# Graph attention passes of a four-layer GNN kernel: one stage per tick for each pair of edge groups, and fifteen row buffers

**Profile.** The page is one execution under the profiler, slowest core; times in us unless marked ns, Lnnn a source line. Parts: engine busy times, 40 slices in busy tenths (PEclk is TensorE's granted clock), DMA queues, the critical chain, the costliest instruction groups (busy, mean ns, idle before and its releaser), DMA issues.

```text
span 3182.4 us, 33478 instructions
## 1 busy us (share of the span) xinstructions
PE 2224.3 (70%) x10859; PEld 1536.8 (48%) x10859; DVE 1423.6 (45%) x3094; ACT 961.5 (30%) x2148; POOL 1357.3 (43%) x1417
## 2 busy tenths in 40 slices
PE   4899999658887787455666667692443444379998
PEld 3566666447766676342333333362333333246666
DVE  6765553636666565543444444442222222432414
ACT  3522221413332332463434343241221222220302
POOL 3000000466666664356666666156666666300000
PEclk9977778867888887676888888695555555589999
DMA  9378852157777775115666666324444554456361
GB/s 215 122 264 279 295 191 102 53 168 226 229 226 225 224 223 171 36 35 160 204 217 210 189 216 212 121 52 100 116 115 109 125 119 111 133 153 194 115 203 51
DMA packets 518583, 517.97 MB, mean 163 GB/s; under 512 B 153344, under 2 KB 463763, under 8 KB 517227
## 3 DMA queue, kind: packets, MB, share of 16 engines
q1 hardware_dynamic: 310349, 267.63, 27.7%
q0 software_dynamic: 50528, 115.22, 14.4%
q10 hardware_dynamic: 157534, 132.98, 13.3%
HBM read 301.53 MB, written 227.32 MB: 166 GB/s over the span
## 4 chain that ended last, share of the span: by engine, by line
PE 39%; another core or an unknown queue 18%; issue 12%; POOL 11%; DVE 9%; DMA 6%; ACT 5%; ACTq 1%; SPq 0%; POOLq 0%; DVEq 0%
PE ps L1570 9%; POOL arena L1041 9%; PE ps L1464 7%; PE ps L1474 6%; PE ps L1646 5%; ACT arena L1072 3%; DMA ends_gat<-arena 2%; PE ps L1603 2%; PE ps L1613 2%; PE ps L1552 2%; DMA ends_attn<-arena 1%; PE ps L1832 1%; DVE arena L1972 1%; DMA arena<-t_gat,src_i 1%
## 5 line engine op out<-in xcount | busy, mean ns | idle before, releaser
L1072 ACT ACTIVATE arena<-ps 128x774 f32<-128x774 f32 (+8 forms) x689 | 496.5, 729 | 1566.2 <-remote 661.2
L1041 POOL DMA_INDIRECT arena<-t_gat,src_i x784 | 740.9, 945 | 376.7 <-issue 222.0
L1646 PE MATMUL ps<-arena 128*128 128x136 f32 (+2 forms) x2352 | 710.1, 463 | 269.1 <-ACT arena L1072 115.8
L1646 PEld LDWEIGHTS ps<-arena 128*128 128x128 f32 x2352 | 472.8, 267 | 438.3 <-issue 242.4
L1041 POOL DMA_INDIRECT arena<-t_attn,src_i x392 | 375.6, 958 | 213.2 <-issue 111.3
L1570 PE MATMUL ps<-arena 128*128 128x384 bf16 x1850 | 307.1, 330 | 42.0 <-DVE nm L2424 25.6
L1570 PEld LDWEIGHTS ps<-arena 128*128 128x128 bf16 x1850 | 182.6, 99 | 166.2 <-issue 49.4
L2322 DVE TENSOR_TENSOR arena<-arena,ps 128x1536 f32<-128x1536 f32 (+1 forms) x196 | 230.3, 1217 | 56.1 <-ACT arena L1211 34.7
L2306 DVE TENSOR_TENSOR dif<-logit,ps 128x64 f32<-128x64 f32 (+2 forms) x147 | 27.6, 187 | 486.2 <-remote 338.4
L1000 POOL TENSOR_TENSOR arena<-arena,r_L_gnn_gamma 128x512 f32<-128x512 f32 (+1 forms) x7 | 8.1, 1154 | 537.6 <-ACT arena L1282 537.5
L1474 PE MATMUL ps<-arena 128*128 128x100 bf16 x1176 | 224.4, 364 | 9.4 <-DVE arena L2102 9.2
(11 more groups left out here) (321 smaller groups left out, 2837.6 us busy)
## 6 DMA issues: line engine op xcount, KB each, us to landing
ends_gat<-arena ACTq DMA_DIRECT2D x98, 774.0 KB
arena<-adj_hbm SPq DMA_DIRECT2D x90, 640.0 KB, 3.9
same_b<-same_hbm SPq DMA_DIRECT2D x294, 128.0 KB
adj_hbm<-arena SPq DMA_DIRECT2D x9, 3200.0 KB, 11.8
ends_attn<-arena ACTq DMA_DIRECT2D x98, 272.0 KB
ends_gat<-arena ACTq DMA_DIRECT2D x98, 258.0 KB
arena<-edst SPq DMA_DIRECT2D x98, 256.0 KB, 4.4
starts_q<-zrow SPq DMA_DIRECT2D x28, 896.0 KB, 6.8
```

The lines of the kernel that those rows point to most:

```text
L1041: g.indirect_dma_start(out=row_b[:, n % RB, k, 0:row_tab[p].shape[1]], out_offset=None, in_=row_tab[p], in_offset=bass.IndirectOffsetOnAxi ...
L1072: return a.activation(o, i, ACT.Copy)
L1646: i = mm(o, same_f[:, g % RB, k, :], msg[:, g % 4, k * W:(k + 1) * W], start=True, stop=True)
```

**Starting point.**

| what | us |
|---|---|
| median of 3 runs | 3182.61 (3164.11 to 3182.86) |
| the profiled execution | 3184.04 |
| its span in the trace | 3182.4 |
| busy over the span: PE, PE weight load, DVE | 2224.3, 1536.8, 1423.6 |
| busy over the span: ACT, POOL | 961.5, 1357.3 |
| the gathers of both GAT passes on POOL (784 of them) | 740.9 busy |
| gat1: first to last gather issued | 1427.20 to 1987.95 |
| gat2: first to last gather issued | 2159.47 to 2713.79 |

**Reference program.**

```python
def gat_conv(h, src, dst, fc_w, attn_l, attn_r, res_w, bias, heads, out_dim):
    n = h.shape[0]
    feat = (h @ fc_w.T).reshape(n, heads, out_dim)
    el = jnp.einsum('nhd,hd->nh', feat, attn_l)
    er = jnp.einsum('nhd,hd->nh', feat, attn_r)
    e = el[src] + er[dst]
    e = jax.nn.leaky_relu(e, NEG_SLOPE)
    m = jax.ops.segment_max(e, dst, num_segments=n)
    ex = jnp.exp(e - m[dst])
    s = jax.ops.segment_sum(ex, dst, num_segments=n)
    alpha = ex / s[dst]
    msg = alpha[:, :, None] * feat[src]
    out = jax.ops.segment_sum(msg, dst, num_segments=n)
    out = out + (h @ res_w.T).reshape(n, heads, out_dim)
    out = out + bias[None, :, :]
    return out
x = gat_conv(node_feats, src, dst, fc1_w, attn_l1, attn_r1, res1_w, bias1, H1, D)
x = jax.nn.elu(x).reshape(x.shape[0], -1)
x = gat_conv(x, src, dst, fc2_w, attn_l2, attn_r2, res2_w, bias2, H2, D)
```

**Modification.** In the GAT passes the row buffers number 15 instead of 8, each 128 + 3 values wide per row instead of 256; Pool no longer waits for PE's sums, only for the messages of the group 15 back. The logits have three buffers instead of two. The steps of a pair are spread: in tick i, DVE does the logits of pair i, the messages of pair i-3, the differences of pair i-2 and the maxima of pair i-1; PE the sums of pair i-3, the turn of the logits of pair i, the turn of the maxima of pair i-1; ACT the copies out and stores of pair i-4 and the exponentials of pair i-2. The attn pass keeps its order.

```diff
-BEHIND = 7
+GAT_ROWS = 15
...
-    for i in range(-2, NPR + 2):
+    for i in range(-2, NPR + 4):
...
         row_b = place(0, P, RB, GC, 2 * D)
+        row_g = place(0, P, GAT_ROWS, GC, D + H2)
...
-        logit = sb("logit", [P, 2, PB * H1])
+        logit = sb("logit", [P, 3, PB * H1])
...
+        LOGITS = {"attn": 2, "gat1": 3, "gat2": 3}
+
+        def rows_at(p, g):
+
+            return row_b[:, g % RB, :, :] if p == "attn" else row_g[:, g % GAT_ROWS, :, :]
...
                     if p == "attn" and n >= AHEAD:
                         pool.wait_ge(dst_done.sem, dst_done.at(p, n, AHEAD))
-                    elif p != "attn" and n >= BEHIND:
-                        pool.wait_ge(sum_done.sem, sum_done.at(p, n, BEHIND))
                     if n >= RB:
                         pool.wait_ge(rows_in.of(n), rows_in.at(p, n, 1))
-                        pool.wait_ge(msg_done.sem, msg_done.at(p, n, RB))
+                    slots = RB if p == "attn" else GAT_ROWS
+                    if n >= slots:
+                        pool.wait_ge(msg_done.sem, msg_done.at(p, n, slots))
                     for k in range(GC):
                         at = n * GC + k
-                        g.indirect_dma_start(out=row_b[:, n % RB, k, 0:row_tab[p].shape[1]], out_offset=None,
+                        g.indirect_dma_start(out=rows_at(p, n)[:, k, 0:row_tab[p].shape[1]], out_offset=None,
...
# ACT
-                    ticks([(evac, 2, -4), (keep_max, 1, -1), (exps, 1, -1), (evac, 2, -3),
-                           (same_f32, 2, 3), (same_f32, 2, 4), (store_ends, 2, -4), (store_ends, 2, -3)])
+                    ticks([(evac, 2, -8), (evac, 2, -7), (same_f32, 2, -2), (same_f32, 2, -1),
+                           (exps, 1, -2), (keep_max, 1, -1), (store_ends, 2, -8), (store_ends, 2, -7)])
...
# PE
-                    ticks([(logit_t, 1, -1), (sums, 2, -4), (max_t, 1, -1), (sums, 2, -3)])
+                    ticks([(sums, 2, -6), (sums, 2, -5), (logit_t, 1, 0), (max_t, 1, -1)])
...
# DVE
-                ticks([(maxima, 1, -1), (terms, 2, 0), (difs, 1, -1), (terms, 2, 1), (messages, 2, -2), (messages, 2, -1)])
+                if p == "attn":
+                    ticks([(maxima, 1, -1), (terms, 2, 0), (difs, 1, -1), (terms, 2, 1), (messages, 2, -2), (messages, 2, -1)])
+                else:
+                    ticks([(terms, 2, 0), (terms, 2, 1), (messages, 2, -6), (messages, 2, -5), (difs, 1, -2), (maxima, 1, -1)])
```

More of the change, by code:

```diff
@@ L1620, in logit_t @@
                         pe.wait_ge(fwd_done.sem, fwd_done.at(p, i, 1))
-                    nc.tensor.transpose(bank(TURN_BANK[p])[0:kh, 0:P], logit[:, i % 2, 0:kh], ident[:, :])\
+                    nc.tensor.transpose(bank(TURN_BANK[p])[0:kh, 0:P], logit[:, i % LOGITS[p], 0:kh], ident[:, :])\
                         .then_inc(logit_t_done.sem, 1)
@@ L2269, in terms @@
                         er_v = er_c[:, g * GC:(g + 1) * GC, er0:er0 + heads]
-                        tt(z_b[:, :, 0:heads], row_b[:, r, :, D:D + heads], er_v, ALU.add)\
+                        tt(z_b[:, :, 0:heads], rows_at(p, g)[:, :, D:D + heads], er_v, ALU.add)\
                             .then_inc(prod_done.sem, 1)
@@ L2273, in terms @@
                     i = g // 2
[L2274 to L2277, removed]
+                    if i >= LOGITS[p]:
+                        dve.wait_ge(logit_t_done.sem, logit_t_done.at(p, i, LOGITS[p]))
+                        dve.wait_ge(dif_done.sem, dif_done.at(p, i, LOGITS[p]))
+                    l = logit[:, i % LOGITS[p], g % 2 * GC * heads:(g % 2 + 1) * GC * heads]
                     if p == "attn":
@@ L2305, in difs @@
                         dve.wait_ge(exp_done.sem, exp_done.at(p, i, 2))
-                    tt(dif[:, i % 2, 0:kh], logit[:, i % 2, 0:kh], bank(TURN_BANK[p])[:, 256:256 + kh], ALU.subtract)\
+                    tt(dif[:, i % 2, 0:kh], logit[:, i % LOGITS[p], 0:kh], bank(TURN_BANK[p])[:, 256:256 + kh], ALU.subtract)\
                         .then_inc(dif_done.sem, 1)
@@ L2320, in messages @@
                     else:
-                        rows_v = bc(row_b[:, r, :, 0:D].rearrange("p k (h c) -> p k h c", h=1), [P, GC, heads, D])
+                        rows_v = bc(rows_at(p, g)[:, :, 0:D].rearrange("p k (h c) -> p k h c", h=1), [P, GC, heads, D])
                     tt(m[:, :, 0:heads * nc_].rearrange("p k (h c) -> p k h c", h=heads), rows_v, e, ALU.mult).then_inc(msg_done.sem, 1)
```

**Effect.** Slower: a run takes 4.7% more time than it did.

The changed kernel takes 3327.72 us (median of 10 runs, 3315.79 to 3338.87) beside 3181.52 us of the kernel before (median of 10 runs): 4.71% slower, ratio 1.0471 with a 95% interval of 1.0447 to 1.0495. The profiled execution has a span of 3339.9 us, 157.5 us more than the one before.

| stretch | before | after | more |
|---|---|---|---|
| start to first gather of gat1 | 1427.2 | 1426.2 | -1.0 |
| gathers of gat1 | 561.7 | 617.0 | 55.3 |
| from there to the first gather of gat2 | 170.6 | 214.7 | 44.1 |
| gathers of gat2 | 555.3 | 584.9 | 29.6 |
| from there to the end | 467.7 | 497.1 | 29.4 |

What follows compares the result with a forecast made beforehand. It took POOL's row gathers to bound the two GAT loops: 139 us held less 15 us at the ends, about 125 us, less some 40 us lost to ACT's loop, gains about 85 us: 3098 us, range 3040 to 3175.

Steps and rivals of the forecast that it cites:

- 73 and 66 us in which POOL was held: GAT gathers: surplus over about 488 us a pass, read as POOL's waits for sums and messages; freed, about 125 us net.
- A term of the sum: End of each GAT pass: two or three more pairs in flight at the last gather, 5 to 10 us more each.
- 306.8 us of ACT's remote waits in gat2: ACT in gat2 before the change: remote waits read as largely for stores to land.
- picture of a loss: GAT loops: freed gathers lengthen stores' landing, ACT's loop takes 12 us a pair, near 3270 us; slower by over 1%: 0.10.
- worry about ACT's two store buffers: ACT's GAT loop: two store buffers, stores last in the tick, near 10 us a pair; some 40 of 125 us lost.

**Why the prediction was wrong.**

The prediction was 3098 us, faster with a chance of 0.70; the kernel became 4.71% slower (1.0447 to 1.0495), 3327.72 us.

**The main cause.** The change removed POOL's wait for PE's sums, and the kernel needed that wait. Taking it alone from the kernel before made it 3.75% slower (1.0339 to 1.0412); putting it back alone into the changed kernel, with room for eleven groups (POOL starts a group when the sums of the group 11 back are done), brought 4.71% down to 1.05% (1.0065 to 1.0145). With room for nine groups only, the kernel stayed 3.63% slower: in gat1 POOL and DVE's logits then waited for each other tick by tick, and the gathers took 653.5 us. What the wait did, by the traces: while POOL gathers, PE's signals of completion (the semaphores that PE raises) reach the engines that wait for them many microseconds after the last record of the work that raises them, and most of the late ones (over 0.3 us) come in a burst 2 to 4 us after POOL stops. The old wait stopped POOL until such a signal had come.

**POOL's waits were taken for loss.** The prediction measured 73 and 66 us in which POOL was held and expected most of them back, since 392 gathers at 1.25 us need only 488 us. This step failed. The held time, in 24 and 23 stops of some 3 us, was when most of PE's late signals came through. Without the wait POOL ran up to 105 us without a stop, the turned maxima, the turned logits and the sums of PE became known late (in gat2 a median of 14.5 us for late signals, 5.2 us before), DVE made its messages later, and POOL was then held by the 15 buffers: 126.5 and 94.6 us, more than the 71.9 and 65.6 us before. The gathers of a pass took 55.3 and 29.6 us longer.

**A term of the sum was too small.** With 15 buffers POOL is further ahead when its last gather is done, and the consumers were the slow side. From the last gather to the last store of the pass it took 67 us in gat1 and 43 us in gat2, where it had been 21 and 15 us. The prediction allowed 5 to 10 us at each end for this; it was 47 and 28 us more.

**Remote waits were put down to stores.** The prediction read 306.8 us of ACT's remote waits in gat2 as largely waits for stores to land. The times of the semaphores show that PE's sums ended all of them. Its picture of a loss (freed gathers lengthen the landing of stores, a pair takes 12 us, 3270 us in all) came near in size, with 12.4 and 11.5 us a pair, but by luck: stores landed as soon as before (4.79 and 4.65 us in gat1, 3.67 and 3.84 us in gat2). Its worry about ACT's two store buffers was right in part: stores in flight make 27.1% of the chain that ended last in gat1, where they made 1.9%. That copies which were held up together then wait for each other's stores would explain this, but is an argument.

**The new order is not the main cost.** With the gathers replaced by plain loads of as many bytes from the sync engine's queue (other rows, so another output), the changed kernel took 2846.44 us, no signal of PE was late in the GAT passes, and a pair took 8.8 us in gat1 and 6.1 us in gat2. So the loop of copies and stores could have kept up with a POOL that needs 10 us a pair, in gat1 with little to spare for making up a delay. With the old order of the ticks put back and the wait still gone, the kernel was as slow as the change (4.61%): the order neither makes the loss nor repairs it.

The Trainium skill, page "SBUF — State Buffer", section "🔬 SBUF: two separate sides", tells of DVE operations that hold up the descriptors that GpSimd writes, and advises to issue such transfers from the queues of ACT or SP. Here it is PE's signals that come late; in the run with loads from the sync engine's queue none of 466 recorded signals of PE was late in the GAT passes.

**What stays open.** What in a gather holds the signals was not separated: the making of descriptors, POOL's queue, or the scattered reads. How the time follows from the lateness was not shown either: signals more than 10 us late number 4 of 327 in the GAT passes before and 87 of 302 after, 49 of 337 with the wait alone taken from the kernel before, but still 40 of 315 with the wait put back at eleven groups, which lost only 1.05%. Whether the array itself stands or only its signal is held was not shown either. After a stop a turn of logits, a turn of maxima and a sum were signalled within 0.17 us of each other (2472.68 to 2472.85 us), while the eight matmuls of one sum alone have records of 2.09 us; that speaks for finished work whose signals were held, but is an argument. The remaining 1.05% with the wait put back may be the order, the buffers or the room of eleven groups; no run tells these apart.

The Trainium skill, page "TensorE: Matmul & The Clock Gate", section "The cost: per-tile semaphore tail", gives 26.3 ns for each increment that PE has to make in turn; the updates 0.03 to 0.10 us apart after a stop are of that order, which would fit increments that were queued; no run here shows it.

**What to carry to other kernels.**

A wait that holds a producer is not always loss: look at what else happens in the gap that it makes before taking it away, above all if the producer makes gathers on POOL. Where a wait is called remote, look up which semaphore ended it and when the instruction that raises it was recorded; here that turned "late stores" into "late signals of PE". And letting a producer run further ahead pays only if its consumers are faster than it is; otherwise it is held at the last buffer instead, and its lead is what is left to do at the end.

**What the runs showed of the hardware.**

While POOL issued indirect gathers, signals of PE came late, those of DVE and ACT did not: in gat2 of the kernel before (from 2200 us on), 92 of 129 recorded signals of PE by a median of 5.2 us, of DVE and ACT none. In the first 4 us of a stretch of gathers in the GAT passes of that kernel PE's signals came at 0.36 per us and 64 of 70 were in time; from 16 to 24 us they came at 0.12 per us and all 26 were late. They came through in bursts, mostly 2 to 4 us after POOL stopped; the first signal came a median of 1.0 us in gat1 and 2.2 us in gat2 after the last packet of the gathers in that kernel (one case after the change, in gat2: last packet 2555.17 us, first signal 2557.31 us). A pause of 3.7 us after every fifth group ended before most had come: 55 of the 85 signals within 4 us of a restart were late, and the kernel stayed at 3337.69 us, 4.0% above before. But it brought signals by itself: 53 late ones came 2 to 6 us after the start of the 30 pauses that nothing lengthened, 60 in the 18 us behind that. The pass over the edges of the attn layer, which the change leaves alone, shows the same: in the kernel before, from 700 us on, 253 of 366 recorded signals of PE were late, by a median of 3.1 us.
